# Projecting Q with features on the partitions, gathering the heads by DMA, and three PSUM banks for the shared stages

### Which function is being tuned?

```python
h = tok_ref(x, ...)                                  # [16, 256, 512]
h = h + attn_ref(layernorm(h), Wq, Wdkv, Wkr, Wukv, Wo)
h = h + ffn_ref(layernorm(h), ...)

def attn_ref(x, ...):                                # 16 heads, DH = 32, ROPE = 64, LATENT = 128
    q = (x @ Wq).reshape(B, S, H, DH + ROPE)
    q_nope, q_rope = q[..., :DH], q[..., DH:]
    c_kv = x @ Wdkv
    kv = (c_kv @ Wukv).reshape(B, S, H, 2 * DH)
    k_nope, v = kv[..., :DH], kv[..., DH:]
    q_rope = apply_rope(q_rope); k_rope = apply_rope(x @ Wkr)
    scores = (q_nope @ k_nope.T + q_rope @ k_rope.T) * scale      # causal
    return (softmax(scores) @ v).reshape(B, S, H * DH) @ Wo
```

### Which lines change?

Q is projected with features on the partitions and all 256 tokens in the free axis: weights stationary, activations moving. QN now has two stages of 2 x 128 features, and QR (in place of QA and QB) has four, each of four heads, with the first half of their rotary features in one half of the bank and the second half in the other. The rotary embedding is applied in that layout, with tables `cos_q` and `sin_q`. The sync engine then moves each head's three groups of 32 partitions into `q_t`, which now holds all 16 heads: 48 transfers for each image. The stage QT, its transposes and its copies are gone, and its bank goes to the shared stages. In the token mixer each weight chunk is split in two pieces, so that the rotary columns of Wq can be put into the new order on their way.

```diff
+def weight_pieces(raw, split, chunk):
+    pieces = []
+    for half in range(2):
+        col = chunk * WCHUNK + half * 512
+        src, dst = raw[:, half * 512:half * 512 + 512], split[:, col:col + 512]
+        k, part = divmod(col // 512, 3)
+        if k < KD and part:
+            base = WQ + k * HEADS * DQK + HEADS * DH
+            src = src.rearrange("q (h i f) -> q h i f", i=2, f=ROPE // 2)
+            dst = split[:, base:base + HEADS * ROPE].rearrange("q (i h f) -> q h i f", i=2, f=ROPE // 2)[:, 8 * part - 8:8 * part]
+        pieces.append((src, dst))
+    return pieces
...
-    4: [("QB", 0, 1), ("LOAD", 1, 0)],
+    4: [("LOAD", 1, 0), ("QR", 0, 3)],
...
-    13: [("QN", 1, 0)],
+    13: [("QR", 1, 0)],
     14: [("CKV", 1, 0), ("KR", 1, 0)],
-    16: [("QN", 1, 1)],
-    17: [("QA", 1, 0)],
-    18: [("QA", 1, 1)],
+    16: [("QN", 1, 0)],
+    17: [("QR", 1, 1)],
+    18: [("QN", 1, 1)],
...
-    STEPS + 2: [("QB", 1, 0)],
+    STEPS + 2: [("QR", 1, 2)],
...
-        if step == 0:
-            before.append(("QT", ahead, 0))
-        if step % 2 == 1 and step < HEADS - 1:
-            before.append(("QT", ahead, (step + 1) // 2))
...
-        shared = [bank(f"shared{i}", [P, 512]) for i in range(2)]
-        qt_bank = bank("qt_bank", [DQK, 2, SEQ])
+        shared = [bank(f"shared{i}", [P, 512]) for i in range(BANKS)]      # BANKS = 3
...
+                    if stage == "QR":
+                        wait(sp, q_rope_ready, b, 4, n + 1)
+                        wait(sp, done["S"], b, HEADS, 4 * n + 4 - HEADS)
+                        for j in range(4):
+                            for i in range(2):
+                                sp.dma_start(q_t[32 * i:32 * i + 32, 4 * n + j, :],
+                                             q_cos[32 * j:32 * j + 32, n % 2, i, :]).then_inc(q_rope_in[n], 16)
+                    if stage == "QN":
+                        wait(sp, q_nope_ready, b, 2, n + 1)
+                        wait(sp, done["S"], b, HEADS, 8 * n + 8 - HEADS)
+                        for i in range(2):
+                            for j in range(4):
+                                sp.dma_start(q_t[ROPE:DQK, 8 * n + 4 * i + j, :],
+                                             q_nope[32 * j:32 * j + 32, n, i, :]).then_inc(q_nope_in[n], 16)
...
-                    if stage == "QT":
-                        wait(act, done["QT"], b, 8, n + 1)
-                        wait(act, done["S"], b, HEADS, 2 * n - 2 if n >= 2 else 0)
-                        act.activation(q_t[:, n % 2], qt_bank[:], ACT.Copy).then_inc(qt_ready, 1)
...
+            def rotate(b, n, ps):
+                x = ps[:].rearrange("q (i s) -> q i s", i=2)
+                wait(dve, done["QR"], b, 4, n + 1)
...
+                dve.tensor_tensor(q_cos[:, n % 2], x, cos_q[:].unsqueeze(1).to_broadcast([P, 2, SEQ]), ALU.mult)
+                dve.tensor_tensor(q_sin[:, n % 2], x[:, ::-1, :], sin_q[:], ALU.mult).then_inc(rope_read, 1)
...
-                    if stage in ("QN", "QA", "QB"):
-                        col = WQ + ("QN", "QA", "QB").index(stage) * 512
-                        last = three(ps[:], [(x_of(k, tile), weight(col + k * HEADS * DQK, 512)) for k in range(KD)])
+                    if stage == "QN":
+                        for i in range(2):
+                            last = three(ps[:, i * SEQ:(i + 1) * SEQ],
+                                         [(weight(WQ + k * HEADS * DQK + (2 * n + i) * P, P), x_of(k, slice(0, SEQ))) for k in range(KD)])
+                    if stage == "QR":
+                        wait(pe, xt_lo_ready, b, 2, 2)
+                        for i in range(2):
+                            last = three(ps[:, i * SEQ:(i + 1) * SEQ],
+                                         [(rope_weight(k, n, i), x_of(k, slice(0, SEQ))) for k in range(KD)])
...
-                    if stage == "QT":
...
-                        for h in range(2):
-                            for t in range(TT):
-                                last = pe.transpose(qt_bank[:, h, t * P:(t + 1) * P], q_tok[:, half, t, 2 * n + h, :], ident[:])
...
-                        wait(pe, qt_ready, b, 8, n // 2 + 1)
+                        if n % 4 == 0:
+                            pe.wait_ge(q_rope_in[n // 4], 128 * (b[1] + 1))
+                        if n % 8 == 0:
+                            pe.wait_ge(q_nope_in[n // 8], 128 * (b[1] + 1))
```

More of the change, by code:

```diff
@@ L192, in low_part @@
             def low_part(k):
[L193 to L196, removed]
+                pool.wait_ge(whi_ready, 2 * k + 2)
+                for (src, high), (_, low) in zip(weight_pieces(wraw[:, k % 2, :], whi, k), weight_pieces(wraw[:, k % 2, :], wlo, k)):
+                    pool.tensor_tensor(low, src, high.bitcast(F32), ALU.subtract).then_inc(wlo_ready, 1)
             low = 0
@@ L220, in high_part @@
                 act.wait_ge(wraw_in[k % 2], 16 * (k // 2 + 1))
-                act.activation(whi[:, k * WCHUNK:(k + 1) * WCHUNK], wraw[:, k % 2, :], ACT.Copy).then_inc(whi_ready, 1)
+                for src, dst in weight_pieces(wraw[:, k % 2, :], whi, k):
+                    act.activation(dst, src, ACT.Copy).then_inc(whi_ready, 1)
                 if 1 <= k and k + 1 < NW:
-                    act.wait_ge(wlo_ready, k)
+                    act.wait_ge(wlo_ready, 2 * k)
                     load_weights(k + 1)
@@ L503 @@
 LAST = [s for s in ORDER if s[1] == 0]
-SHARED = ("XT", "CKV", "KR", "QN", "QA", "QB", "KN", "V", "WO", "X2T")
+SHARED = ("XT", "CKV", "KR", "QN", "QR", "KN", "V", "WO", "X2T")
 def attention(nc, mixed, whi, wlo, ident, rope_tok, rope_feat, causal, h2_dram, x2_dram):
@@ L519, in attention @@
         RING = 6
+        BANKS = 3
         mask = sb("mask", [P, 3 * P])
-        cos_sin = sb("cos_sin", [P, 2, TT, ROPE])
+        cos_q = sb("cos_q", [P, SEQ])
+        sin_q = sb("sin_q", [P, 2, SEQ])
         cos_sin_t = sb("cos_sin_t", [P, SEQ])
@@ L534, in attention @@
         kr_s = sb("kr_s", [ROPE, SEQ])
-        q_tok = sb("q_tok", [P, 2, TT, HEADS, DQK])
-        q_rot = sb("q_rot", [P, 2, 8, ROPE])
+        q_nope = sb("q_nope", [P, 2, 2, SEQ])
+        q_cos = sb("q_cos", [P, 2, 2, SEQ])
+        q_sin = sb("q_sin", [P, 2, 2, SEQ])
         k_t = sb("k_t", [DQK, HEADS, SEQ])
         v_sb = sb("v_sb", [P, 2, TT, HEADS * DH])
-        q_t = sb("q_t", [DQK, 2, 2, SEQ])
+        q_t = sb("q_t", [DQK, HEADS, SEQ])
         probs = sb("probs", [P, RING, 3 * P])
@@ L561, in attention @@
         gates = {e: sem(f"gate_{e}") for e in ("sp", "pool", "dve")}
-        done = {k: sem(f"done_{k}") for k in SHARED + ("QT", "S", "PT", "PV")}
-        PER = {"XT": 2, "CKV": 1, "KR": 1, "QN": 2, "QA": 2, "QB": 2, "KN": 2, "V": 2, "WO": 2, "X2T": 2,
-               "QT": 8, "S": HEADS, "PT": HEADS, "PV": 4}
+        done = {k: sem(f"done_{k}") for k in SHARED + ("S", "PT", "PV")}
+        PER = {"XT": 2, "CKV": 1, "KR": 1, "QN": 2, "QR": 4, "KN": 2, "V": 2, "WO": 2, "X2T": 2,
+               "S": HEADS, "PT": HEADS, "PV": 4}
         xt_hi_ready, xt_lo_ready, ck_hi_ready, ck_lo_ready, kr_read, kr_sum, kr_ready = map(
@@ L569, in attention @@
             sem, ("q_nope_ready", "rope_read", "q_rope_ready", "kn_act", "kn_dve", "v_ready"))
-        qt_ready, max_ready, exp_ready, recip_ready, norm_ready, pt_act, pt_dve, o_hi_ready, o_lo_ready = map(
-            sem, ("qt_ready", "max_ready", "exp_ready", "recip_ready", "norm_ready", "pt_act", "pt_dve",
+        max_ready, exp_ready, recip_ready, norm_ready, pt_act, pt_dve, o_hi_ready, o_lo_ready = map(
+            sem, ("max_ready", "exp_ready", "recip_ready", "norm_ready", "pt_act", "pt_dve",
                   "o_hi_ready", "o_lo_ready"))
+        q_rope_in = [sem(f"q_rope_in{g}") for g in range(4)]
+        q_nope_in = [sem(f"q_nope_in{i}") for i in range(2)]
         h2_ready, x2_ready, h2_stored, x2_stored = map(sem, ("h2_ready", "x2_ready", "h2_stored", "x2_stored"))
@@ L586, in attention @@
         FREES = {"XT": [(xt_lo_ready, 2)], "CKV": [(ck_lo_ready, 1)], "KR": [(kr_read, 1)],
-                 "QN": [(q_nope_ready, 2)], "QA": [(rope_read, 4)], "QB": [(rope_read, 4)],
+                 "QN": [(q_nope_ready, 2)], "QR": [(rope_read, 4)],
                  "KN": [(kn_act, 2), (kn_dve, 2)], "V": [(v_ready, 2)], "WO": [(h2_ready, 2)], "X2T": [(x2_ready, 2)]}
         LAST_USES = {stage: (ahead, n) for stage, ahead, n in
-                     [s for s in ORDER if s[0] in SHARED][-2:] + [(s, 1, n) for s, _, n in FIRST if s in SHARED][-2:]}
+                     [s for s in ORDER if s[0] in SHARED][-BANKS:] + [(s, 1, n) for s, _, n in FIRST if s in SHARED][-BANKS:]}
         def gate(eng, name):
@@ L648, in normalise, with add_rope @@
                                        lnt[j][:, 5, t:t + 1], ALU.mult, ALU.add).then_inc(xn_ready[j], 1)
[L650 to L654, removed]
+            def add_rope(b, n):
+                wait(pool, rope_read, b, 4, n + 1)
```

(54 more changed lines are left out.)

### What did one profiled run look like?

How to read it: one execution, slowest core, us unless ns; L and a number is a source line. 1 busy time by engine, 2 the same in 40 slices (tenths; PEclk the granted TensorE clock), 3 DMA queues, 4 the chain that set the end, 5 groups by cost and what they waited for, 6 DMA issues and landing times. The chain is left out here.

```text
span 1842.7 us, 31262 instructions
## 1 busy us (share of the span) xinstructions
PE 1709.6 (93%) x10912; PEld 1410.5 (77%) x10912; DVE 798.1 (43%) x2385; ACT 815.2 (44%) x2172; POOL 636.3 (35%) x857
## 2 busy tenths in 40 slices
PE   0889699999999999999999987999999999999998
PEld 0888578778777778777787765888888888888887
DVE  8996256655566655566655552111111111112111
ACT  5562265655566555556555553232323233232321
POOL 2564154443454444444444437820202020101110
PEclk9899899999999999999999997999999999999999
DMA  1342101111001110011110004310101010101010
GB/s 54 110 139 87 45 1 36 36 35 33 11 28 35 36 35 15 21 35 36 36 35 13 24 35 154 114 69 0 68 0 68 0 68 0 68 0 68 5 40 23
DMA packets 64313, 79.23 MB, mean 43 GB/s; under 512 B 4672, under 2 KB 38208, under 8 KB 64192
## 3 DMA queue, kind: packets, MB, share of 16 engines
q1 hardware_dynamic: 62032, 71.46, 11.6%
q10 hardware_dynamic: 2160, 6.23, 1.1%
HBM read 44.11 MB, written 33.55 MB: 42 GB/s over the span
## 5 line engine op out<-in xcount | busy, mean ns | idle before, releaser
L1123 DVE TENSOR_TENSOR g_lo<-g_raw,g_hi 128x512 fp32r<-128x512 f32 x128 | 98.2, 767 | 547.8 <-ACT g_hi L1115 547.8
L1112 ACT ACTIVATE g_raw<-up_bank,b 128x512 f32<-128x512 f32 x128 | 88.1, 688 | 499.8 <-PE up_bank L1143 499.8
L672 POOL TENSOR_SCALAR probs<-probs,recips 128x128 f32<-128x128 f32 (+1 forms) x512 | 209.4, 424 | 200.2 <-DVE recips L868 200.2
L752 ACT ACTIVATE probs<-probs,neg_max 128x128 f32<-128x128 f32 (+1 forms) x512 | 226.6, 446 | 12.3 <-DVE neg_max L863 11.2
L1141 PE MATMUL up_bank<-x_hi,up_hi 128*128 128x512 f32 x512 | 203.4, 397 | 12.0 <-POOL up_lo L1092 12.0
L1142 PE MATMUL up_bank<-x_lo,up_hi 128*128 128x512 f32 x512 | 203.1, 397 | 0.0
L1154 PE MATMUL out_bank<-down_lo,g_hi 128*128 128x512 f32 x512 | 202.4, 395 | 0.0
L1155 PE MATMUL out_bank<-down_hi,g_lo 128*128 128x512 f32 x512 | 202.3, 395 | 0.0
L1143 PE MATMUL up_bank<-x_hi,up_lo 128*128 128x512 f32 x512 | 202.0, 394 | 0.0
L1153 PE MATMUL out_bank<-down_hi,g_hi 128*128 128x512 f32 x512 | 201.9, 394 | 0.0
L442 PE MATMUL ypsum<-vt,wts 128*64 128x128 f32 x2048 | 125.6, 290 | 62.4 <-DVE wts L409 62.4
(11 more groups left out here) (169 smaller groups left out, 3380.1 us busy)
## 6 DMA issues: line engine op xcount, KB each, us to landing
mixed<-ystage SPq DMA_DIRECT2D x32, 256.0 KB, 2.0
h_sb<-mixed SPq DMA_DIRECT2D x32, 256.0 KB, 4.1
h_dram<-h_sb SPq DMA_DIRECT2D x16, 512.0 KB, 2.8
x_dram<-x_t SPq DMA_DIRECT2D x16, 512.0 KB, 3.7
x_raw<-x_dram SPq DMA_DIRECT2D x32, 256.0 KB, 5.7
res<-h_dram SPq DMA_DIRECT2D x8, 1024.0 KB, 5.7
out<-res SPq DMA_DIRECT2D x32, 256.0 KB, 2.1
wraw<-weights ACTq DMA_DIRECT2D x10, 512.0 KB, 4.4
```

The source lines that it names most:

```text
L672: ins = pool.tensor_scalar(probs[:, n % RING, cols], probs[:, n % RING, cols], recips[:, n, t:t + 1], 1.0, ALU.mult, ALU.mult)
L752: ins = act.activation(probs[:, n % RING, cols], probs[:, n % RING, cols], ACT.Exp, bias=neg_max[:, n, t:t + 1], scale=-1.0, accum_out=sum ...
```

### How long did it take before?

| What | Before |
|---|---|
| Time, median of 3 runs | 1847.45 us |
| The profiled execution: its time, its span | 1844.47 us, 1842.7 us |
| Mean granted TensorE clock | 0.983 |
| TensorE matmul busy, whole span | 1709.6 us (93%) |
| VectorE, ScalarE, GpSimd busy, whole span | 798.1, 815.2, 636.3 us |
| 300 to 1130 us: VectorE, ScalarE, GpSimd busy of 830 us | 474.51, 474.17, 378.62 us |
| Copies of `q_t` out of PSUM on ScalarE | 128 of 591 ns |
| Load of `h_sb`, issue to landing (median) | 4.1 us |

### Faster or slower?

Slower: a run takes 4.8% more time than it did.

The changed kernel takes 1935.14 us (median of 4 runs, 1933.38 to 1936.39) against 1846.6 us for the kernel before on the same chip: a ratio of 1.0477, 95% interval 1.0451 to 1.0504. It is slower by some 88 us. The profiled execution has a span of 1934.6 us and a mean granted clock of 0.943.

What follows compares the result with a forecast made beforehand. The prediction took TensorE as the bound, busy 784 of 830 us where the change acts. From 1847 us it took 66 for QT and its waits and added back 30, about 1811 us, with 8 chances in 10 for 1782 to 1838.

Steps and rivals of the forecast that it cites:

- The gathers have several steps before the scores want them, and should hide.: Sync engine's transfers of rotated Q into `q_t`: claimed to finish before the scores need them, adding no time.
- The strongest way to end slower: Sync engine: eight QR gathers ahead of store and next load delay that load 2 us; 1860 us, slower chance 0.10.
- The projection itself costs the same: Q projection on TensorE: 144 matmuls of 256 columns replace 72 of 512 an image, about 17 us against 16.6.
- The gain of 4.1 us an image: TensorE in attention: QT's transposes (3.5 us) and waits for rotated Q (0.6) vanish, 66 us over 16 images.
- of which 1.9 would be given back: TensorE's normed-token transposes still wait for GpSimd's layer-norm chain: some 1.9 of 2.9 us an image return, 30 us.
- The third bank: Bank freed from QT for the shared stages: next to nothing gained, as waits for a shared bank were 0.4 us.

### Why was the prediction wrong?

The forecast was 1811 us, below the kernel before; the kernel takes 1935 us. The main cause of the measured outcome: eight small transfers, which gather the third of an image's four rotary groups of Q, are issued by the sync engine, one after the other, ahead of the next image's load. That takes it 4.95 us, so the load goes out 5.3 us later, VectorE waits 5.5 us an image for it in the middle of its list, and TensorE stands 6 to 7 us behind it. With the load alone moved out of the way, ahead of the store by means of a third buffer, and everything else of the change kept, the kernel took 1830.8 us (0.9907 of the kernel before): the late load costs 104 us, and what remains, the change with its load early, gains some 18. The other way round, the kernel before with just eight such transfers added took 1943.7 us (1.0515 of it). And it is mainly the issues, not the bytes: with one transfer of the same 256 KB in place of the eight, the load went out 0.8 us later than in the kernel before instead of 5.3, and the kernel took 1877.3 us.

Point by point:

- **"The gathers have several steps before the scores want them, and should hide."** This is the step that failed. It asked when the moved data are wanted, and the data did arrive in time: TensorE's waits for them come to 0.4 us in the whole attention of the changed kernel. It did not ask who stands behind the gathers in the issuing engine's list. The issue of a transfer takes the sync engine's time, 0.62 us each here, and the next load stood behind eight.
- **The strongest way to end slower**, the gathers ahead of the load, was this mechanism, priced at 2 us of delay and 1860 us, with one chance in ten for any slower end. The mechanism was right and its size was off: 4.95 us of issue. I took half the load's own landing time as a stand-in, where the trace of the kernel before held a nearer bound: its load is two transfers with a span of 1.69 us in the sync engine's list, and eight of those would have been 6.8 us. The price an image was off too. I let the delay eat what was gained; in fact statistics, transposes and scores all shift, because VectorE takes its work in order, and then the clock falls.
- **The clock** was not in the sum. TensorE stood for 6.17 us in one image and then ran at a granted clock of 0.50, the 1.2 GHz level; the clock was at that level for 7 to 10 us of every image. Against the kernel with the early load, an image is 7.21 us longer: 5.65 us until the statistics start, the late load, and 1.56 us from there to the second of the two transposes of the next image's normed tokens, a stretch most of which runs at the low clock. The Trainium skill, page "TensorE: Matmul & The Clock Gate", part 1, tells of these two levels and that an idle TensorE goes to the lower one; the trace agrees, with the 0.50 above.
- **"The projection itself costs the same"**: right. Counted from start to start in one image of each kernel, the six stages of Q hold TensorE for 17.3 us against 17.7.
- **The gain of 4.1 us an image** from the transposes of Q (QT) and their waits, **of which 1.9 would be given back**: the mechanism was right, the size was not. With the load out of the way an image is 1.36 us shorter (54.25 against 55.61), not 2.2. TensorE's own work went with QT as forecast, but between an output projection and the next image's transposes TensorE is not the only one that sets the pace. In one image it waits 0.34 us for VectorE's part of the attention output, 0.71 us for the normed tokens of the second norm, 0.35 and 0.95 us for VectorE to read scores, and 0.94 us for the normed tokens of the first; of such waits the kernel before shows 0.82 us. That is 2.5 us of new waiting, where the forecast had 1.9. Why VectorE's and GpSimd's lists are just that long there was read from the waits and not tested.
- **And with nothing but those eight gathers moved behind the load the gain was zero** (1847.5 us); with one transfer in their place, also behind the load, it was within noise (1843.8 us). In the kernel before the statistics start 12.5 us after the store in most images, and the load lands only 0.1 to 0.45 us ahead of them. Less TensorE work cannot bring them forward while the load goes out 7.5 us after the store: in these two kernels they waited for it 9.9 and 11.0 us over 14 images, and started at 13.0 us in the mean. In the first of the two the ninth head's scores also waited for their late gathers, 14 times for up to 3.6 us. Nor is it the load's own conditions that hold it: in one image of the kernel before the store that frees its buffer had landed 2.8 us after its issue and the second norm had read the tokens at 5.2 us, but the load stands in the list behind the store of `x_t`, whose data came at 6.7 us. A list with the load ahead of that store, in two buffers, was not run.
- **The third bank**: the changed kernel shows no new wait for a shared bank, but it was not tried alone, and stays open. Ahead of the first image's store the three kernels that no longer lose the 88 us still lose 0.4, 5.0 and, with the third buffer, 7.1 us. In all three the first statistics start 2.8 to 5.4 us later than in the kernel before, in the trace after a wait for a table of the new layout; with the third buffer the second image's load, which still stands behind its gathers, adds a wait of 5.0 us. No run changed either of these alone.

### What carries over to other kernels?

Before work moves from a compute engine to DMA, count the issues and not only the bytes, and read what stands behind them in the issuing engine's list: a transfer that hides may still delay one that does not. The Trainium skill, page "DMA: Bandwidth & Descriptors", section "Rules for kernel authors", says to coalesce many small transfers, since below 64 KB one pays mostly overhead; here one issue for 256 KB took 0.65 us, about as long as one for 32 KB (0.62).

A load that nobody waits for may have no slack: set its landing against the start of its reader before shortening what lies between. Here a third buffer, which let the load go out early, turned a loss of 88 us into a gain of some 18.

Work taken from the busiest engine counted here only up to the next chain beside it (1.4 us of 4.1 an image); look for the stretch where several chains arrive together, and take back there.

### What did the runs show of the hardware?

- The sync engine's issue time followed neither bytes nor landing: a 32 KB gather from 32 partitions to 32 others took 0.62 us of its list (eight in 4.95 us) and 1.9 us to land, one transfer of 256 KB into 64 partitions 0.65 us, a 512 KB store 0.38 us and 2.8 us to land. The store of `x_t`, whose data were ready at 730.30 us, was issued at 735.46 us, right behind the eight.
- TensorE's clock fell also around idle stretches shorter than the 6 to 7 us of the changed kernel. With one transfer per group TensorE waited 2.4 to 4.1 us once an image for VectorE to read scores, and in 13 of 14 images the granted clock was then 0.50: around a wait of 2.53 us that ended at 710.99 us it was 0.50 from 710.6 to 717.5 us. Not every such wait did it: with one transfer after the load there were five of 2.3 to 3.0 us, and the clock fell at three. In the kernel with one transfer per group a load that brought the statistics 1.5 us later (14.21 against 12.68 us) went with an image 2.4 us longer.
- How long the load took to land went with what stood ahead of it in the list: 4.1 us (median) in the kernel before, right behind the 512 KB store of `x_t`; 4.8 us with one 256 KB transfer ahead of that store as well; 4.2 us with the same 256 KB as eight issues over 4.95 us; and 3.2 us right behind eight 32 KB gathers, with no large store just ahead. No run changed the landing alone.
